# Attention scores as three rounded products, with keys split per head on GpSimd and VectorE

**Profile.** The page is one execution under the profiler, slowest core; times in us unless marked ns, Lnnn a source line. Parts: engine busy times, 40 slices in busy tenths (PEclk is TensorE's granted clock), DMA queues, the critical chain, the costliest instruction groups (busy, mean ns, idle before and its releaser), DMA issues. The chain is left out here.

```text
span 1168.9 us, 25261 instructions
## 1 busy us (share of the span) xinstructions
PE 1138.0 (97%) x6608; PEld 958.7 (82%) x6608; DVE 631.3 (54%) x1635; ACT 652.7 (56%) x1433; POOL 576.2 (49%) x663
## 2 busy tenths in 40 slices
PE   7988999999979999999999999999999999999998
PEld 5866788888858888888888888888888887888885
DVE  6299998888853343434444444344443444554555
ACT  4344555555557777777777777777777774000000
POOL 0178899889945555545555555545555551000000
PEclk9999999999989999999999999999999999999999
DMA  6555333442268888787879788887879763463421
GB/s 236 203 175 171 109 118 117 148 130 82 90 201 282 267 285 278 266 279 261 289 249 305 251 282 269 272 280 264 283 261 299 247 221 100 135 188 113 135 80 72
DMA packets 202167, 242.36 MB, mean 207 GB/s; under 512 B 18835, under 2 KB 166803, under 8 KB 200724
## 3 DMA queue, kind: packets, MB, share of 16 engines
q1 hardware_dynamic: 182162, 174.70, 46.9%
q0 software_dynamic: 18432, 67.12, 16.8%
q10 hardware_dynamic: 1538, 0.13, 0.1%
HBM read 202.04 MB, written 39.85 MB: 207 GB/s over the span
## 5 line engine op out<-in xcount | busy, mean ns | idle before, releaser
L861 DVE CUSTOM_DVE_ANT_0 prob<-scores,mask 128x544 f32<-128x544 f32 x256 | 185.5, 725 | 362.1 <-PE scores L708 356.6
L813 POOL TENSOR_SCALAR pn<-prob,rtotal 128x544 f32<-128x544 f32 x256 | 190.9, 746 | 232.1 <-DVE rtotal L869 201.1
L708 PE MATMUL scores<-k_raw,q_raw 128*128 128x288 f32 (+1 forms) x1024 | 279.9, 397 | 4.7 <-DVE top_s L861 2.6
L738 PE MATMUL outT<-pT,v_raw 128*128 128x128 f32 x2048 | 270.3, 275 | 0.0
L738 PEld LDWEIGHTS outT<-pT,v_raw 128*128 128x128 f32 x2048 | 248.8, 192 | 0.0
L769 ACT ACTIVATE prob<-prob,nbias,q_scale 128x544 f32<-128x544 f32 x256 | 215.3, 841 | 48.3 <-DVE nbias L873 44.4
L708 PEld LDWEIGHTS scores<-k_raw,q_raw 128*128 128x128 f32 x1024 | 181.8, 193 | 63.0 <-issue 32.1
L757 ACT COPY pT<-probsT 128x512 f32<-128x512 f32 x256 | 150.2, 587 | 113.8 <-PE probsT L719 103.4
L177 POOL DMA_INDIRECT v_raw<-in_v_c,row_now x128 | 140.3, 1096 | 38.4 <-issue 25.5
L477 POOL TENSOR_TENSOR o_raw<-o_raw,v_raw 128x256 f32<-128x256 f32 x160 | 142.3, 909 | 27.4 <-ACT o_raw L436 26.9
L719 PE MATMUL probsT<-ident,pn 128*128 128x128 f32 x1024 | 153.9, 273 | 0.0
(11 more groups left out here) (98 smaller groups left out, 1412.6 us busy)
## 6 DMA issues: line engine op xcount, KB each, us to landing
k_raw<-in_kT SPq DMA_DIRECT2D x512, 128.0 KB
kq_fresh<-o_raw SPq DMA_DIRECT2D x80, 256.0 KB, 2.3
q_raw<-kq_fresh SPq DMA_DIRECT2D x32, 512.0 KB, 4.5
heads_out<-o_out SPq DMA_DIRECT2D x32, 384.0 KB
o_raw<-heads_out SPq DMA_DIRECT2D x6, 2048.0 KB, 9.5
wo_raw<-in_w_all SPq DMA_DIRECT2D x11, 1024.0 KB, 5.5
k_raw<-kq_fresh SPq DMA_DIRECT2D x64, 128.0 KB
wo_raw<-in_woT SPq DMA_DIRECT2D x8, 1024.0 KB, 11.6
```

Source lines behind the costliest of these rows:

```text
L708: mm = nc.tensor.matmul(out[:, at * PSIZE:(at + many) * PSIZE], q_raw[:, par, h * P:(h + 1) * P], k_raw[:, par, first + at:first + at + ma ...
L738: mm = nc.tensor.matmul(out, v_raw[:, par, c, hd], pT[:, w.slot(2), c * P:(c + 1) * P], start=(c == 0 and w.slot(GROUP) == 0), stop=False, ...
L813: nc.gpsimd.tensor_scalar(pn[:, v.slot(NS), :], prob[:, v.slot(NS), :], rtotal[:, v.slot(NS):v.slot(NS) + 1], 1.0, ALU.mult, ALU.mult).the ...
L861: nc.vector.tensor_tensor_reduce(prob[:, p4, :], scores(v.slot(2)), mask[:, places(h).start * S:places(h).start * S + KEYS], 1.0, -3e38, A ...
```

**Starting point.**

| | before |
|---|---|
| median of 3 runs | 1171.1 us (1170.88 to 1171.35) |
| profiled execution | 1171.02 us |
| its span | 1168.9 us |
| granted TensorE clock, mean | 0.996 |
| TensorE busy | 1138.0 us (97%) |
| VectorE busy | 631.3 us (54%) |
| ScalarE busy | 652.7 us (56%) |
| GpSimd busy | 576.2 us (49%) |
| HBM traffic | 207 GB/s over the span |

**Task.**

```python
q, k, v = x @ Wq.T, x @ Wk.T, x @ Wv.T           # 32, 8, 8 heads of 128
q, k = rope(rmsnorm(q, q_norm_w), pos), rope(rmsnorm(k, k_norm_w), pos)
kc, vc = k_cache[block_table], v_cache[block_table]   # 16 pages of 32 keys per sequence
k_all, v_all = concat(kc, k), concat(vc, v)           # 512 cached + 32 fresh keys
scores = einsum('bqhd,bkhd->bhqk', q, repeat(k_all, 4)) / sqrt(128)
probs = softmax(where(valid, scores, -1e30))
o = einsum('bhqk,bkhd->bqhd', probs, repeat(v_all, 4))
x = x + o @ Wo.T
x = x + einsum('bct,bcd->bdt', x, weights[condition])
```

**Patch.** The score products of each unit become three rounded ones per half of 272 keys: rounded queries by rounded keys, rounded queries by the keys' remainder, remainder of the queries by rounded keys. GpSimd writes the rounded keys of each unit, VectorE subtracts them from the keys to give the remainder; ScalarE rounds the queries of four heads in one copy and VectorE subtracts. The units are processed one step later from the transposes on, the buffers of exponentials double from four to eight, VectorE's reciprocal moves to the front of its step and the key subtraction stands last, and GpSimd scales before it rounds and gathers. The four gathers of a sequence are issued at heads 1, 2, 3, 4 in place of 1, 3, 5, 6. SyncE's loads wait for the remainders in place of the scores.

```diff
--- before.py
+++ after.py
@@ -36,6 +36,7 @@
 
 PLACES = NPP + 2
 GROUP = 4
+EVERY = 1
 TOK = B * S
 TILES = TOK // P
 BT = P // S
@@ -51,7 +52,7 @@
 HI_AT = (1, 3, 4, 5)
 LO_AT = (2, 4, 5, 6)
 GATHER_LAG = 6
-GATHER_AT = (1, 3, 5, 6)
+GATHER_AT = (1, 2, 3, 4)
 ATTN_IN = 16 * (3 + BT)
 VCH = CACHED // P
 TRIP = 16
@@ -586,14 +587,18 @@
     s = Scope(nc)
     sb, sem = s.sb, s.sem
     with s.ctx:
-        NS = 4
+        NS, NPN = 8, 4
         k_raw, v_raw, ident, q_scale = sh.k_raw, sh.v_raw, sh.ident, sh.q_scale
         k_in, v_in = sh.k_in, sh.v_in
         v_fresh, q_raw = sh.v_fresh, sh.q_raw
+        k_hi = sb("k_hi", [P, 2, KEYS], F32R)
+        k_lo = sb("k_lo", [P, 2, KEYS], F32R)
+        q_hi = sb("q_hi", [P, 2, GROUP // EVERY, P], F32R)
+        q_lo = sb("q_lo", [P, 2, GROUP // EVERY, P], F32R)
         seq_f = sb("seq_f", [P, B])
         mask = sb("mask", [P, S + KEYS])
         prob = sb("prob", [P, NS, KEYS])
-        pn = sb("pn", [P, NS, KEYS])
+        pn = sb("pn", [P, NPN, KEYS])
         top_s = sb("top_s", [P, NS])
         nbias = sb("nbias", [P, NS])
         total = sb("total", [P, NS])
@@ -611,6 +616,7 @@
         pool_passed, dve_passed = sem("pool_passed"), sem("dve_passed")
         vf_in, q_in, o_sent = sh.vf_in, sh.q_in, sh.o_sent
         scale_moved, first_split = sem("scale_moved"), sem("first_split")
+        khi_done, klo_done, qhi_done, qlo_done = sem("khi_done"), sem("klo_done"), sem("qhi_done"), sem("qlo_done")
         s_done, mask_done, max_done, bias_done = sem("s_done"), sem("mask_done"), sem("max_done"), sem("bias_done")
         exp_done, rec_done, pn_done = sem("exp_done"), sem("rec_done"), sem("pn_done")
         pt_done, pt_evac, pv_done, o_evac = sem("pt_done"), sem("pt_evac"), sem("pv_done"), sem("o_evac")
@@ -642,9 +648,13 @@
 
             return u.per(TRIP, plus)
 
-        def places(h):
-
-            return slice(1 - h % 2, 1 - h % 2 + NPG)
+        def splits(u, plus=0):
+
+            return u.per(EVERY, plus)
+
+        def rounded(u):
+
+            return u.slot(EVERY) == EVERY - 1
 
         def places(h):
 
@@ -653,9 +663,31 @@
         FIRST = (NPG + 1) // 2
         AT = 512 - FIRST * PSIZE
 
-        def scores(i):
-
-            return SP_[i].rearrange("p a c -> p (a c)")[:, AT:AT + KEYS]
+        def scores(u):
+
+            if rounded(u):
+                return SP_[u.slot(2)][:, :, 0:HALF]
+            return SP_[u.slot(2)].rearrange("p a c -> p (a c)")[:, AT:AT + KEYS].rearrange("p (a c) -> p a c", a=2)
+
+        def halves(ap):
+
+            return ap.rearrange("p (a c) -> p a c", a=2)
+
+        def part_slot(u):
+
+            return (u.j // EVERY) % 2
+
+        def head_keys(par, h):
+
+            return k_raw[:, par, places(h), h * PSIZE:(h + 1) * PSIZE]
+
+        def split_out(buf, u):
+
+            return buf[:, part_slot(u), :].rearrange("p (n c) -> p n c", c=PSIZE)
+
+        def group_queries(par, h):
+
+            return q_raw[:, par, h * P:(h + GROUP) * P].rearrange("p (e c) -> p e c", c=P)[:, EVERY - 1:GROUP:EVERY, :]
 
         block = s.ctx.enter_context(nc.Block())
 
@@ -684,7 +716,10 @@
                     page = page_numbers(nc, sh.table, b)
                     sp.wait_ge(sh.attn_in, ATTN_IN)
 
-                    wait(sp, s_done, before(1))
+                    wait(sp, qlo_done, before(GROUP))
+                    wait(sp, klo_done, before(EVERY))
+                    if EVERY > 1:
+                        wait(sp, s_done, before(1) - 1)
                     load_fresh(nc, sh, kq_f, par, b)
                     load_pages(par, page)
                     wait(sp, fpv_done, before(GROUP))
@@ -698,17 +733,30 @@
             def step(u):
                 if u.within(UNITS):
                     par, h = (u.j // HK) % 2, u.j % HK
-                    if h == 0:
+                    if rounded(u):
+                        wait(pe, klo_done, splits(u, 1))
+                    elif h == 0:
                         wait(pe, k_in[par], trips(u) * (16 * PLACES))
-                        wait(pe, q_in[par], trips(u) * 16)
+                    if u.slot(GROUP) == 0:
+                        wait(pe, qlo_done, groups(u, 1))
                     wait(pe, max_done, u.n(-1))
-                    first, cols = places(h).start, slice(h * PSIZE, (h + 1) * PSIZE)
-                    out = scores(u.slot(2))
-                    for at, many in ((0, FIRST), (FIRST, NPG - FIRST)):
-                        mm = nc.tensor.matmul(out[:, at * PSIZE:(at + many) * PSIZE], q_raw[:, par, h * P:(h + 1) * P],
-                                              k_raw[:, par, first + at:first + at + many, cols], start=True, stop=True)
+                    if rounded(u):
+                        qh, ql = (t[:, groups_slot(u), u.slot(GROUP) // EVERY, :] for t in (q_hi, q_lo))
+                        for half in range(2):
+                            ks = slice(half * HALF, (half + 1) * HALF)
+                            kh, kl = k_hi[:, part_slot(u), ks], k_lo[:, part_slot(u), ks]
+                            out = SP_[u.slot(2)][:, half, 0:HALF]
+                            nc.tensor.matmul(out, qh, kh, start=True, stop=False)
+                            nc.tensor.matmul(out, qh, kl, start=False, stop=False)
+                            mm = nc.tensor.matmul(out, ql, kh, start=False, stop=True)
+                    else:
+                        first, cols = places(h).start, slice(h * PSIZE, (h + 1) * PSIZE)
+                        out = SP_[u.slot(2)].rearrange("p a c -> p (a c)")[:, AT:AT + KEYS]
+                        for at, many in ((0, FIRST), (FIRST, NPG - FIRST)):
+                            mm = nc.tensor.matmul(out[:, at * PSIZE:(at + many) * PSIZE], q_raw[:, par, h * P:(h + 1) * P],
+                                                  k_raw[:, par, first + at:first + at + many, cols], start=True, stop=True)
                     mm.then_inc(s_done, 1)
-                v = u.back(3)
+                v = u.back(4)
                 if v.within(UNITS):
                     wait(pe, pn_done, v.n(1))
                     if v.slot(2) == 1:
@@ -716,14 +764,14 @@
                     wait(pe, pt_evac, v.n())
                     at = v.slot(2) * S
                     for c in range(4):
-                        tr = nc.tensor.transpose(TPa[:, c * P:(c + 1) * P], pn[:, v.slot(NS), at + c * P:at + (c + 1) * P], ident[:, :])
+                        tr = nc.tensor.transpose(TPa[:, c * P:(c + 1) * P], pn[:, v.slot(NPN), at + c * P:at + (c + 1) * P], ident[:, :])
                     tr.then_inc(pt_done, 1)
                     if v.slot(2) == 1:
 
-                        at = (v.slot(NS) - 1) * KEYS + CACHED
+                        at = (v.slot(NPN) - 1) * KEYS + CACHED
                         both = pn[:, :, :].rearrange("p u c -> p (u c)")[:, at:at + 2 * S]
                         nc.tensor.transpose(TPf[0:2 * S, 0:P], both, ident[:, :]).then_inc(ft_done, 1)
-                w = u.back(4)
+                w = u.back(5)
                 if w.within(UNITS):
                     par, h = (w.j // HK) % 2, w.j % HK
                     hd = slice(h * D, (h + 1) * D)
@@ -745,10 +793,20 @@
                         nc.tensor.matmul(bank, v_fresh[:, par, h // GROUP, :], pT_fresh[:, groups_slot(w), :],
                                          start=False, stop=True, skip_group_check=True).then_inc(fpv_done, 1)
 
-            run(pe, step, 4)
+            run(pe, step, 5)
 
         @block.scalar
         def _(act):
+            def round_queries(g):
+
+                par, h = (g.j // HK) % 2, g.j % HK
+                if h == 0:
+                    wait(act, q_in[par], trips(g) * 16)
+                wait(act, s_done, g.n(-GROUP))
+                nc.scalar.copy(q_hi[:, groups_slot(g), :, :], group_queries(par, h)).then_inc(qhi_done, 1)
+
+            round_queries(Unit(0, 0))
+
             def step(u):
                 v = u.back(3)
                 if v.within(UNITS):
@@ -769,6 +827,9 @@
                     nc.scalar.activation(prob[:, u.slot(NS), :], prob[:, u.slot(NS), :], ACT.Exp,
                                          bias=nbias[:, u.slot(NS):u.slot(NS) + 1], scale=q_scale[:, bass.ds(u.n(), 1)],
                                          accum_out=total[:, u.slot(NS):u.slot(NS) + 1]).then_inc(exp_done, 1)
+                g = u.back(-GROUP)
+                if g.slot(GROUP) == 0 and g.within(UNITS):
+                    round_queries(g)
                 w = u.back(4)
                 if w.within(UNITS) and w.slot(GROUP) == GROUP - 1:
                     par, h = (w.j // HK) % 2, w.j % HK
@@ -787,13 +848,25 @@
                     else:
                         nc.scalar.copy(o_out[:, par, (GROUP - KEPT) * P:], bank).then_inc(o_evac, 1)
 
-            run(act, step, 4)
+            run(act, step, 4, straight_end=True)
 
         @block.gpsimd
         def _(pool):
             nc.gpsimd.memset(pT_fresh[:, :, :], 0.0).then_inc(fresh_zero, 1)
 
```

(56 more changed lines are left out.)

**Forecast.** TensorE was taken to bound attention, before and after; six rounded products for four score records, less waits, should save 0.16 us in each of 256 units: 1171 - 0.16 x 256 = 1130 us, 8 in 10 between 1108 and 1165.

**Effect.** Run time went up by 3.2%.

The kernel became slower: 1208.55 us median (1208.16 to 1209.29) against 1171.22, a ratio of 1.032 with a 95% interval of 1.030 to 1.034. The forecast was 1130 us, and faster.

The account below looks back on a forecast made before the run.

Parts of the forecast that it names:

- TensorE sets the end before the change: Attention stage: TensorE busy 550.0 of 550 us; the other engines have 0.67 to 1.6 us a unit to spare.
- Six rounded products for four records save 0.17 us a unit: TensorE's attention scores: six products of 272 columns take 0.74 us against 0.91 for four full-precision records.
- The 0.23 us that was named as the most: TensorE's attention scores: the largest saving per unit, if nothing but the columns counts.
- 207 units at 2.66 us each: Attention before the change: TensorE's 550 us counted as 207 units of 2.66 us each.
- TensorE's new 2.45 to 2.49 us: Attention after the change: TensorE's time per unit, with the other engines' 2.14 us below it.
- GpSimd and VectorE at 2.14 us a unit each: Attention after the change: GpSimd 1.39 + 0.75 us for rounding; VectorE 1.08 + 1.06 us for subtractions.
- TensorE stays nearly full: Attention: with 0.3 us left on the other engines, about a tenth to a quarter of the saving goes to waits.
- the strongest way to the other side: Attention: VectorE's subtraction and GpSimd's SBUF passes hold each other up, GpSimd about 2.85 us a unit, 1220 us; slower overall 0.17.
- Moving gathers forward only takes pressure off the values: Attention: issuing gathers earlier was claimed only to ease the values; no size given.
- The 806 ns from which the prediction took its price for the subtraction: VectorE: the projection's 806 ns for 512 columns priced the 544-column key subtraction at some 0.86 us.

**Why the prediction was wrong.**

The main cause: VectorE's key subtraction reads both operands from SBUF. It held up GpSimd instructions that started while it ran, and was held up itself by a scaling or rounding that ran when it started. With a comparison in its place that reads one of the two operands from PSUM, writes the same number of elements and has the same waits (its results are not the keys' remainders), the kernel took 1158.8 in place of 1208.6 us: 50 us, more than the whole loss of 37. Without the second SBUF operand the change would have been a gain of 12 us. Instruction by instruction: 63 gathers started during the pass in either run; with two SBUF operands 62 of them took about 1.56 in place of 1.10 us, with one operand none.

The parts, each as the difference of two runs, in one of the orders in which they can be taken:

| | us | step |
|---|---|---|
| before | 1171.2 | |
| rounded products, with both key passes cut to 32 of 544 keys | 1135.4 | -36 |
| and GpSimd rounding all keys | 1147.5 | +12 |
| and VectorE's full pass with one SBUF operand | 1158.8 | +11 |
| and its second SBUF operand (the change) | 1208.6 | +50 |

The sizes hang on that order: with GpSimd's rounding cut to 32 keys, VectorE's whole subtraction with both operands in SBUF cost only 9 us (1144.0 against 1135.4).

Point by point:

- TensorE sets the end before the change: right. It was busy 550 of 550 us, and it gained as soon as the new passes were cut.
- Six rounded products for four records save 0.17 us a unit: right in the sum, and partly by luck. With both key passes cut the period (the time per unit in the middle of attention) fell from 2.518 to 2.354 us, 0.164 us, at the same granted clock of 1.00. But where nothing came between, the six took 0.82 us and not 0.74, as the second started 0.20 us behind the first, against 0.92 us for the four before. That is 0.10 us; the other 0.07 came from the products with the values in front of them (0.89 to 0.82 us), which the sum left out. The 0.23 us that was named as the most did not show.
- "207 units at 2.66 us each", and "TensorE's new 2.45 to 2.49 us": a misreading. In the 550 us there are 219 units of 2.51 us (207 of them would fill 520 us), and TensorE's new pace is 2.35 us. It did little harm, as the other engines' shares were divided by the same wrong count: with 219, GpSimd's work before was 1.31 us a unit and not 1.39, and with the 0.75 us of the new pass 2.06; VectorE comes to 2.08. The room left on this reckoning was 0.27 to 0.29 us in place of 0.31 to 0.35, and the forecast of 1130 us rests on the saving alone, which the count does not touch.
- GpSimd and VectorE at 2.14 us a unit each: a little too much for the passes by themselves (rounding 0.65 us when undisturbed, subtraction 0.72; GpSimd was busy 1.98 us a unit with the comparison that reads PSUM), but after the change GpSimd was busy 465.1 us for 209 units, 2.23 us each. The mean hid the worst stretch: three to four units in a row with a gather took GpSimd about 3.1 us each (0.73 + 0.64 + 1.56 us and gaps) against TensorE's 2.35. It may round only two units ahead and waited 17.8 of the 550 us for scores before it might round on, so its spare time between the rows of gathers was not all of use. Spreading the gathers over heads 1, 3, 5, 6 gave 1188.7 us, 20 better.
- **The step that failed**: that with 0.3 us to spare "TensorE stays nearly full", a tenth to a quarter of the saving being lost. It lost all of it and 37 us more: TensorE stood 41 of 550 us, waiting for the subtraction (24.7 us) and the scaling (16.0 us). The prediction put the hold-up between VectorE's subtraction and GpSimd at nothing in its sum and named it only as the strongest way to the other side, with 1220 us. That mechanism is what happened, at 1208.6, and it was given too small a chance. That the two times are so near is in part luck: it reckoned with GpSimd at 2.85 us a unit on average, and the period was 2.63.
- "Moving gathers forward only takes pressure off the values": half right. With the gathers late TensorE waited 21 us for values; with them early and in a row GpSimd fell behind.

The trace of before had the sign. In attention no large two-operand pass of VectorE ran beside GpSimd, but in the projections such passes did (a timeline, then the durations of the weight subtraction, least/median/most in ns):

```profile
149.38 0.73 POOL L477 TENSOR_TENSOR o_raw<-o_raw,v_raw 128x256 f32<-128x256 f32 x1
149.42 1.25 DVE L567 TENSOR_TENSOR o_raw<-o_raw,v_raw 128x512 f32<-128x512 f32 x1
...
152.47 0.68 DVE L567 TENSOR_TENSOR o_raw<-o_raw,v_raw 128x512 f32<-128x512 f32 x1
...
L554 DVE TENSOR_TENSOR w_lo<-wo_raw,w_hi x35: 683/686/1215, 51.4 to 288.7; 128x512 fp32r<-128x512 f32 x35
```

The pass that started 0.04 us behind GpSimd's took 1.25 in place of 0.68 us and ended 0.56 us after it. The 806 ns from which the prediction took its price for the subtraction are a mean of 27 passes of about 0.69 us and 8 of 1.21 us, and each of these 8 started during a pass of GpSimd and ended 0.55 us after it. This showed the mechanism before the change; what it would cost in attention it did not show.

The trace after the change shows the mechanism: a subtraction that started 0.05 us behind a GpSimd scaling took 1.23 instead of 0.72 us and ended 0.57 us after the scaling; the rounding begun behind it took 1.10 instead of 0.63 us. The Trainium skill, "SBUF — State Buffer", section "SBUF: two separate sides", says that a VectorE instruction with two SBUF inputs and a GpSimd instruction that reads SBUF take turns on a shared pair of ports, the later one blocked until the first is done. The trace agrees for these passes by the numbers just given, but for 0.13 to 0.15 us by which each ended sooner than after a full stop. For a gather as the earlier one it agrees only in part: after the change 60 subtractions started while a gather ran and none took more than 0.73 us, while with GpSimd's rounding cut to 32 keys 17 of 109 took 1.26 to 1.32 us and ended 0.56 us behind the gather. The same page of the Trainium skill, section "Who interferes with whom", says that a sum along the rows (tensor_reduce) never contends on this chip; putting one over the same 544 keys in the subtraction's place gave 1158.7 us and not one stretched gather among the 63 that started during it, which agrees, and equals the 1158.8 us of the pass with its operand in PSUM. That section of the Trainium skill also tells that in a probe tensor_tensor did not stall a DMA issued by GpSimd, and gives as the reason, marked as inferred, that writing the descriptors needs only the pair's write interface. Here the indirect gather did get longer, from a median of 1095 to 1528 ns, and went back to 1095 with the operand in PSUM; for this kind of DMA the measurement decides.

Left open: how the 50 us divide between GpSimd's longer instructions and VectorE's. Cutting the new pass of either engine to 32 keys brought the kernel below its time before (1144.0 us without GpSimd's, 1147.5 without VectorE's), so it takes both.

**What to carry to other kernels.**

Before work is moved from a full TensorE to VectorE and GpSimd, add up what the two need together where VectorE reads two operands from SBUF, not each alone. Such a pass counted on GpSimd's account too: here its second SBUF operand cost 50 us and the rest of the pass 11. Compare the worst run of units (here four with a gather) with the new pace of the bottleneck, not the mean, and ask how many units the helper may run ahead. Take the count of units and the time from one and the same stretch. And look behind a mean: the 806 ns of one subtraction were two durations, and the longer one was the warning.

**What the runs showed of the hardware.**

- A subtraction of 128x512 or 128x544 elements with two SBUF operands on VectorE stretched an indirect gather on GpSimd that started during it, from 1.10 us to between 1.42 and 1.59 us. The 77 stretched gathers after the change all ended 0.97 us after the subtraction. A subtraction that started during a gather was mostly not stretched: none of 60 after the change, 17 of 109 with the rounding cut to 32 keys, and these 17 started 0.69 to 0.75 us before the gather's end.
- Tiny instructions pay as well: the 128x1 product of two SBUF operands on VectorE had a mean of 160 ns before, and 372 ns with the key pass's second operand in PSUM, GpSimd being busy 81% of that stretch. The 97 of 256 that took over 0.25 us there all ended within 0.03 us of the end of a GpSimd instruction.
- VectorE's mask pass of 128x512 elements (a tensor_scalar from SBUF to SBUF, with one large operand) was stretched too, depending on where it fell and not only on how busy GpSimd was: 487 ns before, 468 ns after the change with GpSimd busy 85% of the stretch, 787 ns in that same run with the operand in PSUM, 1822 ns with the gathers spread. There 24 of the 32 took 2.07 to 2.44 us and ended 0.28 us after the end of the third or fourth GpSimd instruction in a row, so the wait was not over with the first. The maximum, with one operand in PSUM, kept its 707 to 725 ns in every run.
- TensorE's rounded products of 272 columns mostly started 0.12 to 0.13 us apart (0.46 ns a column), against 0.227 us for those of 512 in the closing stage (0.44 ns), so the rate per column nearly held for half the width. The second of a unit's six came 0.20 us after the first in the stretch shown.
